# A Mamba-and-mixture block on one core: dx loaded ahead of dt, stores split by block of channels

### What does this kernel compute?

```python
# x, z = split(layernorm(u) @ W_in.T + b_in); x, z: (B, T, 512)
delta = softplus(delta_raw @ W_dt.T + b_dt)
A = -exp(A_log)                                  # (512, 16)
def step(h, xs):
    dt_t, x_t, Bt, Ct = xs
    dA = exp(dt_t[..., None] * A)
    dB = dt_t[..., None] * Bt[:, None, :]
    h = h * dA + x_t[..., None] * dB
    y_t = einsum('bdn,bn->bd', h, Ct)
    return (h, y_t)
y = (scan(step) + x * D) * silu(z)
x = u + y @ W_out.T + b_out
x = x + mixture(layernorm(x))   # 4 experts, each relu(x Wi + low-rank) Wo, the best 2 weighted
```

### What was edited?

`load_rep` issues dx ahead of dt, and each has its own pair of semaphores: GpSimd waits for dx alone, ScalarE for dt alone. `store_rep` issues four DMAs of 256 KB in place of two of 512 KB: dx and dt of the first block, then dx and dt of the second; each block has a semaphore, and a load waits only for its own block's two stores. ScalarE waits, ahead of each half of z_dt and e_dt, for the stores of that half. `store_out` has one more wait, for the store of the chunk before.

```diff
@@ block_program
...
-        rep_loaded = [sem(f"rep_loaded{i}") for i in range(2)]
+        rep_stored = [sem(f"rep_stored{m}") for m in range(M)]
+        dt_loaded = [sem(f"dt_loaded{i}") for i in range(2)]
+        dx_loaded = [sem(f"dx_loaded{i}") for i in range(2)]
...
@@ -441,10 +443,10 @@
 
             def load_rep(c, m):
 
-                for kind, dst in enumerate((dt_rep, dx_rep)):
+                for kind, dst, loaded in ((1, dx_rep, dx_loaded), (0, dt_rep, dt_loaded)):
                     for n in range(4):
                         sp.dma_start(dst[m % 2][32 * n:32 * n + 32, :, :],
-                                     rep_dram[kind, m].rearrange("(j d) t -> d j t", j=J)).then_inc(rep_loaded[m % 2], 16)
+                                     rep_dram[kind, m].rearrange("(j d) t -> d j t", j=J)).then_inc(loaded[m % 2], 16)
 
             def load_bc(which, k):
 
@@ -470,11 +472,11 @@
             def store_rep(c, pair):
 
 
-                back = [(rep_loaded[i], 256 * c - (128 if pair == 0 else 0)) for i in range(2)]
+                back = [(loaded[i], 128 * c - (64 if pair == 0 else 0)) for loaded in (dt_loaded, dx_loaded) for i in range(2)]
                 waits(*back, (delta_ready, 2 * c + pair + 1), (dx_ready, 2 * c + pair + 1))
-                for kind, src in enumerate((e_dt, z_dt)):
-                    sp.dma_start(rep_dram[kind, 2 * pair:2 * pair + 2].rearrange("m p t -> p m t"),
-                                 src[:]).then_inc(rep_stored, 16)
+                for i in range(2):
+                    for kind, src in ((1, z_dt), (0, e_dt)):
+                        sp.dma_start(rep_dram[kind, 2 * pair + i], src[:, i, :]).then_inc(rep_stored[2 * pair + i], 16)
 
             def chunk_rows(dram, c):
                 return dram[bass.ds(c, 1)]
@@ -482,7 +484,7 @@
             def store_out(t, when, job, c, par):
 
                 dst = chunk_rows(out, chunk_of(c, when))
-                waits(read_by(f"K{t}", c, AHEAD[when]))
+                waits(read_by(f"K{t}", c, AHEAD[when]), (out_stored[t], 16 * chunk_of(c, when)))
                 sp.dma_start(dst[:, t * P:(t + 1) * P, :].rearrange("o p d -> p (o d)"),
                              x1[odd_of(par, when)][:, t, :]).then_inc(out_stored[t], 16)
 
@@ -506,7 +508,7 @@
                         load_bc(1, KG - 1)
                     if "main" in parts and k == 1 and m + 1 < M:
 
-                        waits(*past(m), (rep_stored, 64 * c + 32 * (2 if m >= 1 else 1)))
+                        waits(*past(m), (rep_stored[m + 1], 32 * (c + 1)))
                         load_rep(c, m + 1)
                     if "pre" in parts and s == 2 and (not isinstance(c, int) or c + 2 < NC):
 
@@ -531,7 +533,7 @@
                         sp.dma_start(xr[:], src.rearrange("o (t p) d -> p (o t) d", p=P)).then_inc(xr_loaded, 16)
                     if "pre" in parts and s == 13:
                         store_rep(c + 1, 0)
-                        waits((rep_stored, 64 * (c + 1) + 32), *past(M - 1))
+                        waits((rep_stored[0], 32 * (c + 2)), *past(M - 1))
                         load_rep(c + 1, 0)
                     if "pre" in parts and s >= 12:
 
@@ -699,8 +701,7 @@
                     nc.scalar.activation(dt_st[:], ps[:], ACT.Identity, bias=b_x_sb[:, 0:1]).then_inc(dt_hi, 1)
                 elif letter == "D":
 
-                    if i % 2 == 0:
-                        at_least(act, rep_stored, 64 * q + 32 * (i // 2))
+                    at_least(act, rep_stored[(i + 2) % M], 32 * (q + i // 2))
                     ps, free = wait_filled(act, job[:2], c, when)
                     nc.scalar.activation(z_dt[:, i % 2, :], ps[:], ACT.Relu, bias=b_dt_sb[:, i:i + 1])
                     nc.scalar.activation(e_dt[:, i % 2, :], ps[:], ACT.Abs, bias=b_dt_sb[:, i:i + 1]).then_inc(free, 1)
@@ -779,7 +780,7 @@
                             keep_state(c - 1, (par - 1) % BATCH, STEPS - 1, j // 2)
                         if "main" in parts:
                             if j == 0 and k == 0:
-                                act.wait_ge(rep_loaded[m % 2], 256 * c + 128 * (m // 2 + 1))
+                                act.wait_ge(dt_loaded[m % 2], 128 * c + 64 * (m // 2 + 1))
                             if j in (0, 2):
                                 at_least(act, state_kept, 2 * (STEPS * c + s) - 1 + j // 2)
                             nc.scalar.activation(decay[:, j, :], dt_rep[m % 2][:, j, :], ACT.Exp,
@@ -1043,7 +1044,7 @@
 
                 m, k = divmod(s, KG)
                 if k == 0:
-                    pool.wait_ge(rep_loaded[m % 2], 256 * c + 128 * (m // 2 + 1))
+                    pool.wait_ge(dx_loaded[m % 2], 128 * c + 64 * (m // 2 + 1))
                 if m == 0:
                     pool.wait_ge(b_loaded[k], 64 * (c + 1))
                 at_least(pool, nsum_done, STEPS * c + s - 3)
```

More of the change, by code:

```diff
@@ L336, in block_program @@
         (w_first, w_later, zeroed, a_ready, raw_rounded, weights_split, xin_loaded, ln1_part, ln1_root, ln1_newton, xn_ready,
-         dt_hi, exp_dt, log_dt, delta_ready, dx_ready, bc_stored, rep_stored, ln1_var, ln2_var, ln1_halved,
+         dt_hi, exp_dt, log_dt, delta_ready, dx_ready, bc_stored, ln1_var, ln2_var, ln1_halved,
          ln2_halved) = (sem(n) for n in (
@@ L340, in block_program @@
             "ln1_newton", "xn_ready", "dt_hi", "exp_dt", "log_dt", "delta_ready", "dx_ready",
-            "bc_stored", "rep_stored", "ln1_var", "ln2_var", "ln1_halved", "ln2_halved"))
-        rep_loaded = [sem(f"rep_loaded{i}") for i in range(2)]
+            "bc_stored", "ln1_var", "ln2_var", "ln1_halved", "ln2_halved"))
+        rep_stored = [sem(f"rep_stored{m}") for m in range(M)]
+        dt_loaded = [sem(f"dt_loaded{i}") for i in range(2)]
+        dx_loaded = [sem(f"dx_loaded{i}") for i in range(2)]
         b_loaded = [sem(f"b_loaded{k}") for k in range(KG)]
```

### What did one profiled run look like?

One profiled execution on the slowest core, in us unless ns is written; L12 is line 12 of the kernel. 1 busy time (PEld: TensorE's weight loads), 2 busy tenths in 40 slices (PEclk: granted clock), 3 DMA queues, 4 the chain that ended last, 5 costly groups with the idle time before them and its releaser, 6 DMA issues.

```text
span 2144.1 us, 28538 instructions
## 1 busy us (share of the span) xinstructions
PE 1694.9 (79%) x7648; PEld 945.6 (44%) x7648; DVE 1861.0 (87%) x2256; ACT 1423.5 (66%) x2756; POOL 1886.6 (88%) x892
## 2 busy tenths in 40 slices
PE   2444669798887979888797988889798888977898
PEld 1112225454544545454444544445354444544574
DVE  1899989899998989999998999989899999989810
ACT  3565667677686767768676776867677676766532
POOL 1999999899998999999998989989899998989701
PEclk8676779999998999999998999999999999989999
DMA  5535453543545444444545354354535535453100
GB/s 176 142 87 123 111 136 92 132 116 100 127 98 149 100 115 116 110 120 98 148 103 134 90 130 117 84 148 103 143 81 132 127 86 121 102 151 87 33 8 13
DMA packets 145762, 235.19 MB, mean 110 GB/s; under 512 B 21040, under 2 KB 45872, under 8 KB 145072
## 3 DMA queue, kind: packets, MB, share of 16 engines
q1 hardware_dynamic: 145584, 233.18, 43.2%
HBM read 190.11 MB, written 42.99 MB: 109 GB/s over the span
## 4 chain that ended last, share of the span: by engine, by line
PE 31%; POOL 27%; issue 18%; DVE 8%; DMA 7%; SPq 4%; ACT 3%; POOLq 0%; DVEq 0%; ACTq 0%
POOL hs L1050 13%; POOL hs L1062 7%; PE bank L586 6%; PE bank L632 5%; PE y_ps L651 5%; PE bank L637 4%; PE bank L619 4%; PE bank L600 4%; DMA b_rep<-bc_scratch 4%; DVE decay L964 3%; DVE hs L954 3%; SPq L446 2%; DMA rep_scratch<-z_dt 2%; POOL e_dt L1040 2%; POOL z_gate L1003 2%
## 5 line engine op out<-in xcount | busy, mean ns | idle before, releaser
L1050 POOL TENSOR_TENSOR hs<-dx_rep,b_rep 128x2048 f32<-128x2048 f32 x256 | 1163.6, 4546 | 106.8 <-DMA dx_rep<-rep_scratch 83.0
L964 DVE TENSOR_TENSOR_SCAN decay<-decay,state,hs 128x512 f32<-128x512 f32 x704 | 880.6, 1275 | 103.4 <-POOL hs L1050 89.0
L785 ACT ACTIVATE decay<-dt_rep,a_sb 128x512 f32<-128x512 f32 x1024 | 677.3, 684 | 31.9 <-DMA dx_rep<-rep_scratch 14.7
L651 PE MATMUL y_ps<-hs,nsum 128*32 128x512 f32 x2048 | 298.3, 658 | 212.9 <-POOL hs L1062 102.7
L954 DVE TENSOR_TENSOR hs<-decay,c_rep 128x1024 f32<-128x1024 f32 x352 | 422.9, 1201 | 0.0
L964 DVE TENSOR_TENSOR_SCAN hs<-decay,state,hs 128x512 f32<-128x512 f32 x320 | 405.9, 1268 | 1.3 <-ACT decay L785 0.7
L1062 POOL TENSOR_TENSOR hs<-hs,c_rep 128x1024 f32<-128x1024 f32 x160 | 379.4, 2371 | 5.4 <-ACT state L799 3.7
L632 PE MATMUL bank<-ident,r 128*128 128x128 f32 x1920 | 291.8, 314 | 67.8 <-ACT r L763 28.6
L632 PEld LDWEIGHTS bank<-ident,r 128*128 128x128 f32 x1920 | 267.5, 223 | 134.5 <-ACT r L763 33.0
L619 PE MATMUL bank<-w_i_sb,x_t 128*128 128x512 f32 x512 | 257.8, 627 | 50.0 <-ACT e_dt L706 15.9
L799 ACT COPY state<-decay 128x2 f32<-128x2 f32 x352 | 56.6, 161 | 334.1 <-DVE hs L954 326.7
(11 more groups left out here) (99 smaller groups left out, 1730.2 us busy)
## 6 DMA issues: line engine op xcount, KB each, us to landing
dt_rep<-rep_scratch SPq DMA_DIRECT2D x256, 256.0 KB, 4.4
dx_rep<-rep_scratch SPq DMA_DIRECT2D x256, 256.0 KB, 7.2
b_rep<-bc_scratch SPq DMA_DIRECT2D x256, 64.0 KB, 2.8
rep_scratch<-e_dt SPq DMA_DIRECT2D x32, 512.0 KB, 2.8
rep_scratch<-z_dt SPq DMA_DIRECT2D x32, 512.0 KB, 3.7
c_rep<-bc_scratch SPq DMA_DIRECT2D x256, 64.0 KB, 2.1
xin<-in_u SPq DMA_DIRECT2D x16, 512.0 KB, 3.9
xr<-in_u SPq DMA_DIRECT2D x16, 512.0 KB, 4.2
```

What stands on the lines that cost most here:

```text
L651: mm = pe.matmul(y_ps[32 * j:32 * j + 32, :], nsum[:], hs[s % 4][:, j, :], start=k == 0, stop=k == KG - 1)
L785: nc.scalar.activation(decay[:, j, :], dt_rep[m % 2][:, j, :], ACT.Exp, scale=a_sb[:, J * s + j:J * s + j + 1]).then_inc(decay_ready, 1)
L964: v.tensor_tensor_scan(hs[s % 4][:, j, :] if kept else decay[:, j, :], decay[:, j, :], hs[s % 4][:, j, :], state[:, b, n:n + 1], ALU.mult, ...
L1050: nc.gpsimd.tensor_tensor(hs[s % 4][:], dx_rep[m % 2][:], b_rep[:, k, :].unsqueeze(1).to_broadcast([P, J, T]), ALU.mult).then_inc(input_re ...
```

### How long did it take before?

| what | value |
|---|---|
| time, median of 3 runs | 2143.67 us (2138.79 to 2143.72) |
| the profiled execution's own time | 2145.87 us |
| its span in the trace | 2144.1 us |
| GpSimd (POOL) busy | 1886.6 us, 88% |
| VectorE (DVE) busy | 1861.0 us, 87% |
| TensorE (PE) busy | 1694.9 us, 79% |
| ScalarE (ACT) busy | 1423.5 us, 66% |
| DMA | 235.19 MB, 43.2% of 16 engines on the one queue that SyncE feeds |

### Faster or slower?

Faster: a run takes 3.5% less time than it did.

The kernel after takes 2069.12 us (median of 4 runs, 2067.05 to 2070.45) against 2143.69 us before (2138.79 to 2146.46): ratio 0.9654, 95% interval 0.9634 to 0.9673, or 74.6 us less. The profiled execution has a span of 2068.6 us.

What follows compares the result with a forecast made beforehand. The prediction took GpSimd to bound the kernel, VectorE close behind. Some 75 of 83.0 us of dx waits would go, 12 us taken off for what comes back: 2143.67 - 63 = 2081 us, range 2060 to 2112.

Steps and rivals of the forecast that it cites:

- GpSimd bounds the kernel, and its wait for dx is what can be had: GpSimd, busy 1886.6 of 2144.1 us, inside the steady part waits for little but replicated dx, 83.0 us in 30 waits.
- The swap brings dx 4.7 us sooner: In the loads, dx takes dt's place: issue ends 1.9 us sooner, landing 4.4 us after issue instead of 7.2.
- Splitting the stores brings the first block's dx perhaps 0.5 us sooner: Before the loads, not waiting for the second block's stores gives perhaps 0.5 us; two more stores cost 0.47 us each.
- Of 83 us some 75 leave GpSimd's path: Of GpSimd's 83.0 us of dx waits some 75 should go, the 4.4 us wait for block 0 nearly whole.
- VectorE gives 12 us back: VectorE, 1.6 us a chunk less busy than GpSimd, shows its TensorE waits; dt, B loads, SyncE lose slack: 12 us off.
- dt, now last, could come too late for ScalarE: VectorE waits for decays, two stores delay SyncE; at 5.5 us a chunk, 83 us return: about 2150 us; slower, chance 0.03.

### Why was the prediction right, and which terms were off?

Main cause: GpSimd, which is busy for 1886 us before and after, stopped waiting for the replicated dx. Those waits fell from 83.0 us in 30 to 0.6 us in one, and the time from 2143.7 to 2069.1 us. What did it is that dx is loaded ahead of dt and is waited for on its own semaphore: with this part alone, stores as before, the kernel took 2072.6 us, 72.1 us less, against 74.6 for the whole change, and 6.2 us of the waits were left. With the loads in the new order but one semaphore for both tiles, or with two semaphores but dt first, each on top of the split stores, it took 2108.9 and 2114.6 us.

- **GpSimd bounds the kernel, and its wait for dx is what can be had.** Right. Its busy time did not move, its idle time fell by 75.6 us, and the time by 74.6. VectorE's waits for GpSimd's products fell with it, from 89.0 to 3.0 us (25.5 us of the 89.0 stood at the start, where VectorE now waits 19.9 us for ScalarE).
- **The swap brings dx 4.7 us sooner.** Right. In one chunk with the swap alone, stores as before, the last dx load landed 11.0 us after dx had been made, in place of 15.6: 4.6 us sooner. By the medians a load of dx lands 4.6 us after its issue and one of dt 7.2, the mirror of 4.4 for dt and 7.2 for dx before, and dx is issued ahead of dt's 1.8 us of issues. In the stretch of the loads the 16 DMA engines are full, so that who comes second waits for the first one's bytes:

```profile
DMA packets 1344, 2.38 MB, mean 238 GB/s; under 512 B 184, under 2 KB 184, under 8 KB 1344
...
q1 hardware_dynamic: 1344, 2.38, 104.2%
```

  That is the kernel before from 1027 to 1037 us of its span; at 238 GB/s one tile's 1 MB takes 4.4 us, and as the second tile is issued 1.8 us behind the first, it should land some 2.6 us later after its issue, an estimate; 2.6 to 2.8 were measured. By the Trainium skill (DMA: Bandwidth & Descriptors, section "Queues, rings and completion order") each DMA engine consumes the descriptors of a ring in order, and the traces agree: 4.4 and 4.6 us for whichever tile goes first, 7.2 us for the other.
- **Splitting the stores brings the first block's dx perhaps 0.5 us sooner.** Too small. The first load now goes 3.1 us after the first store, where it went after 4.65: 1.55 us sooner. With the store part alone the kernel took 2113.0 us, 31.8 us less than before, and the short waits for block 2 (the third block of 128 channels of a chunk, stored with the fourth) vanished. With both parts little of this shows: in one chunk in the middle dx lands 1.6 us before GpSimd wants it, and the kernel without the split stores is within the noise of the one with them.
- **Of 83 us some 75 leave GpSimd's path.** Somewhat low: 82.4 did. In that chunk dx lands 5.8 us sooner, 9.8 us after it has been made in place of 15.6, where I had 5.2. That clears nearly all of the long waits, of which the longest was 6.1 us, and the waits for block 2 go too.
- **VectorE gives 12 us back.** Too large, and by another mechanism. 82.4 us of waits went and 75.6 us of idle time, so 6.8 us came back on balance. The forecast was that VectorE's own waits for TensorE's sums would show, and that the loads of B would have less slack; the first hardly changed (us in total, times, longest; first before, then after), and GpSimd's waits for B are 1.1 us:

```profile
DVE gated L865 <- PE y_ps L651: 43.3, 31, 3.5
DVE gated L866 <- PE y_ps L653: 45.5, 31, 3.7
```

  What came back is mostly GpSimd waiting for VectorE: for the layernorm statistics 24.2 us in 2 waits became 33.8 us in 13. Smaller rows moved both ways: 2.0 us more for TensorE's sums, 4.4 us less put down to ScalarE, and 4.8 us less without a named releaser. One chunk in the middle (us from job U, which makes dx, to the next; then the busy us of PE, PEld, DVE, ACT and POOL; first before, then after):

```profile
1019.02:1142.35 123.33, 103.20 (x485) 58.59 (x484) 115.89 (x141) 88.53 (x172) 117.23 (x56) 0.97 0.46 116
985.48:1103.27 117.79, 102.18 (x484) 58.06 (x483) 115.44 (x141) 88.42 (x172) 117.16 (x56) 0.97 0.49 122
```

  GpSimd was idle for 6.1 us of this chunk before and is for 0.6 after. VectorE, busy for 115.4 of the 117.8 us, is at times a little behind where GpSimd asks for its results. (Over twelve chunks the mean length fell less, from 123.8 to 119.2 us.) The waits for the statistics go with the absence of the dx waits: with the loads swapped and the stores as before they were 35.0 us in 12, and in the three kernels that kept over 50 us of waits for the loads 24.1 us in 2. That VectorE's tightness is what makes them is read from the traces; no run isolates it.
- **dt, now last, could come too late for ScalarE** (the way to end slower). It did not: ScalarE's waits for the loads were 14.7 us in 7 before and are 8.8 us in one after, that of the start. dt lands about where dx landed before (7.2 us after issue, issued last), and past the start ScalarE waited for no load. The split stores have a part in this: with the loads swapped and the stores as before, ScalarE waited 14.7 us in 5 for dt, of which 8.8 were that of the start.

The sum was 2143.7 - 75 + 12 = 2081 us against 2069.1 measured. The 12 us between them are the two terms, both off towards the longer time: 7.4 us more of the waits went, and 5.2 us less came back (the spans and the medians differ by the last us).

### What carries over to other kernels?

When two engines wait for two transfers on one full queue, issue first what the bounding engine needs, and give each engine a semaphore of its own: here, with the stores split, either half alone left the kernel at 2109 to 2115 us, both together gave 2069. Then compare when each consumer wants its tile with when the last of its loads lands, and not with the median load; a second measure for the same wait (here the split stores, 31.8 us alone) adds next to nothing once the wait is nearly zero (2072.6 us without it, 2069.1 with it, within the noise). With the bounding engine's busy time unchanged, its idle time by releaser is a ledger: the fall of its idle time, 75.6 us, was the measured gain to 1 us. A row of it can carry the wrong name, as the 4.4 us put down to ScalarE did.

### What did the runs show of the hardware?

Halving a store from 512 KB to 256 KB shortened its landing by less than half. The first two stores of a pair, before (dt's, then dx's) and after (dx's, then dt's of the first block), in the chunks shown above, with us to landing:

```profile
rep_scratch<-e_dt SPq DMA_DIRECT2D x1, 512.0 KB, 2.8
rep_scratch<-z_dt SPq DMA_DIRECT2D x1, 512.0 KB, 3.9
...
rep_scratch<-z_dt SPq DMA_DIRECT2D x1, 256.0 KB, 2.1
rep_scratch<-e_dt SPq DMA_DIRECT2D x1, 256.0 KB, 2.3
```

Each took about as long to issue (0.38 and 0.47 us before, 0.34 to 0.46 after). The load waits for two stores of 256 KB, not for two of 512 KB: from the first store to the first load 3.1 us in place of 4.65. Doubling the number of store issues added about 0.9 us to SyncE's queue for each pair, in the time in which it had waited for the landing anyway.
